# An eight-core embedding tower kernel: two-tile PSUM banks for the first groups, fewer VectorE low parts, a split in two goes, and one event for each later gather

### Which function is being tuned?

```python
e = stack([tbl_f[ids[:, f]] for f in range(39)], axis=1)          # 1024 x 39 x 16, gathered rows
z0 = einsum('bid,bjd->bdij', e, e).reshape(B, 16, 39 * 39)
cur0 = relu(einsum('bdk,kl->bld', z0, W0))                          # L = 128
next_h, direct0 = split(cur0, 2, axis=1)                            # 64 and 64 rows
z1 = einsum('bid,bjd->bdij', e, next_h).reshape(B, 16, 39 * 64)
cur1 = relu(einsum('bdk,kl->bld', z1, W1))
z = sum(concatenate([direct0, cur1], axis=1), axis=-1)
h = relu(concatenate([z, dense_ctx], axis=1) @ W_top1 + b_top1)
h = relu(h @ W_top2 + b_top2)
y = h @ W_top3
```

### What was edited?

Four things are altered. (1) For layer 0 of the two narrow blocks, a group's replicated tiles lie two to a bank, part 0 in banks 0 and 1 and part 1 in banks 2 and 3; such a group waits only for the last product that read its own banks. The first six groups multiply in two pieces, groups 3 and 4 change places in the order, and `FRONT` gives new places to the early replications. (2) Groups 19, 20, 21, 23 and 26 have no low part on VectorE any more, and group 26 none on GpSimd; those tiles are weighed whole. (3) The last block's split is done in two goes: its first three steps after group 21, the other two after group 22. (4) Each gather of the later quarters waits for an event of its own: a count of products, replications or weighings. The constants `SEL_AFTER` and `TOP_AFTER` are the new product counts of the same groups as before.

```diff
@@ -57,7 +57,7 @@
 GROUP = 4
 GROUPS = (
-    (0, 0, 0), (0, 0, 1), (0, 1, 0), (1, 0, 0), (0, 1, 1), (1, 0, 1), (1, 0, 2), (1, 0, 3), (1, 0, 4),
+    (0, 0, 0), (0, 0, 1), (0, 1, 0), (0, 1, 1), (1, 0, 0), (1, 0, 1), (1, 0, 2), (1, 0, 3), (1, 0, 4),
     (1, 1, 0), (1, 1, 1), (1, 1, 2), (0, 2, 0), (0, 2, 1), (1, 1, 3), (1, 1, 4),
     (1, 2, 0), (1, 2, 1), (0, 3, 0), (0, 3, 1), (1, 2, 2), (1, 2, 3), (1, 2, 4),
     (1, 3, 0), (1, 3, 1), (0, 4, 0), (0, 4, 1), (1, 3, 2), (1, 3, 3), (1, 3, 4),
@@ -72,17 +72,40 @@
     return GROUP if layer else min(GROUP, C0 - GROUP * part)
+FIRST_PAIRS = 6
+def banks(g):
+    layer, b, part = GROUPS[g]
+    return 2 * part
+def packed(g):
+    layer, b, _ = GROUPS[g]
+    return layer == 0 and b < HALVES
+def room_after(g):
+    if packed(g):
+        return max((m for m in range(g) if not packed(m) or banks(m) == banks(g)), default=None)
+    return g - 1
 def pieces(g):
     n = tiles_in(g)
-    return [(0, n)] if WIDTH[GROUPS[g][1]] < QCOLS else [(0, 2), (2, n)]
-BY_VECTOR = (12, 13, 17, 18, 19, 20, 21, 23, 24, 25, 26, 27, 28, 29, 30, 33, 34)
+    return [(0, n)] if FIRST_PAIRS <= g and WIDTH[GROUPS[g][1]] < QCOLS else [(0, 2), (2, n)]
+BY_VECTOR = (12, 13, 17, 18, 24, 25, 27, 28, 29, 30, 33, 34)
 POOL_FROM = 20
-POOL_FIRST_LAYER = {25: [(2, 4, "p")], 26: [(2, 3, "p")]}
+POOL_FIRST_LAYER = {25: [(2, 4, "p")]}
 def split_of(g):
@@ -122,21 +145,23 @@
 BANK0, BANK1, BANK_COPY = (0, 1, 0, 2, 0), (2, 3, 1, 3, 1), (2, 3, 1, 0, 2)
-REP_AT = {(2, 0): 2, (2, 1): 3, (3, 1): 4, (11, 0): 12, (12, 1): 13, (12, 3): 14, (13, 2): 15, (14, 2): 16, (15, 3): 17, (17, 0): 18, (18, 0): 19, (18, 3): 20, (19, 2): 21, (24, 3): 26, (25, 2): 27, (22, 3): 24, (23, 3): 25, (20, 2): 22, (21, 2): 23}
-for n in (*range(5, 12), *range(28, N)):
+FRONT = {(1, 2): 2, (2, 0): 3, (3, 1): 4, (4, 1): 5, (5, 0): 6, (5, 3): 7}
+REP_AT = {**FRONT, (11, 0): 12, (12, 1): 13, (12, 3): 14, (13, 2): 15, (14, 2): 16, (15, 3): 17, (17, 0): 18, (18, 0): 19, (18, 3): 20, (19, 2): 21, (24, 3): 26, (25, 2): 27, (22, 3): 24, (23, 3): 25, (20, 2): 22, (21, 2): 23}
+for n in (*range(8, 12), *range(28, N)):
     REP_AT[(n - 2, 1 if n > 15 else 2)] = n
 GATHER_AFTER = (
     (),
-    (1, 2, 3, 4, 4, 5, 6, 7, 8, 9),
-    (10, 11, 11, 12, 13, 14, 14, 15, 16, 17),
-    (19, 20, 21, 22, 23, 24, 25, 26, 27, 28),
+    (("p", 2), ("p", 4), ("p", 5), ("p", 8), ("p", 9), ("p", 11), ("p", 13), ("p", 14), ("p", 15), ("p", 16)),
+    (("p", 17), ("r", 12), ("p", 18), ("r", 13), ("w", 12), ("r", 14), ("r", 15), ("p", 23), ("w", 14), ("r", 17)),
+    (("p", 26), ("w", 16), ("p", 27), ("p", 28), ("p", 29), ("w", 18), ("p", 31), ("r", 21), ("p", 33), ("p", 34)),
 )
-SPLIT_AFTER = {1: 1, 10: 2, 16: 3, 22: 4}
+SPLIT_AFTER = {1: (1, 0, 5), 10: (2, 0, 5), 16: (3, 0, 5), 21: (4, 0, 3), 22: (4, 3, 5)}
 DIRECT_AFTER = {12: 0, 13: 1, 19: 2, 24: 3, 31: 4}
 CUR_AFTER = {14: 0, 18: 1, 25: 2, 32: 3}
 LOW_W1_AFTER = {5: 0, 6: 1, 7: 2, 8: 3, 9: 4}
@@ -146,7 +171,7 @@
 HIGH_W1_AT, HIGH_W0_AT, LOW_W0_AFTER = 5, 8, 11
-SEL_AFTER, TOP_AFTER = 7, 14
+SEL_AFTER, TOP_AFTER = 13, 20
 TOP_LOADS = 2
 TOP_COLS = 2 * H1 + H1 // P * H2 + H2 // P + H1 // P + H2 // P
 TOP_SMALL = tuple((TOP_COLS - a, TOP_COLS - e) for a, e in ((8, 6), (6, 2), (2, 0)))
@@ -247,6 +272,11 @@
         def copies(b):
             return acc[0:K0, BANK_COPY[b], 0:WIDTH[b]]
+        def replicated(g):
+            if packed(g):
+                return rep[:, banks(g):banks(g) + 2, :].rearrange("p k (t c) -> p (k t) c", t=2)
+            return rep[:, :, 0:WIDTH[GROUPS[g][1]]]
         @block.sync
         def _(sp):
             sp.dma_start(rows_sb[:, :, :, :], rows).then_inc(ids_in, 16)
@@ -279,7 +309,8 @@
             for q in range(QUARTERS):
                 for turn in range(PER_LANE):
                     if q:
-                        pool.wait_ge(prod_done, GATHER_AFTER[q][turn])
+                        after, count = GATHER_AFTER[q][turn]
+                        pool.wait_ge({"p": prod_done, "r": rep_done, "w": main_done}[after], count)
                     gather(q, turn)
             for g in range(N):
                 for a, e, kind in split_of(g):
@@ -351,7 +382,8 @@
         @block.vector
         def _(dve):
-            def split(stage):
+            def split(stage, first, end):
                 half = stage < HALVES
                 turns = HALF_TURNS if half else PER_LANE
@@ -359,20 +391,24 @@
                 columns = x_half[:, stage, :] if half else x_parts[:, stage - HALVES, :]
                 whole = rows.rearrange("p f d -> p d f")
                 part = [parts[:, :, i * turns:(i + 1) * turns] for i in range(PARTS)]
-                if stage == 0:
-                    dve.wait_ge(pads_done, 1)
-                dve.wait_ge(rows_in[stage], 16 * turns)
-                if stage:
-                    dve.wait_ge(x_turned, stage)
-                nc.vector.tensor_copy(part[0], whole).then_inc(split_step, 1)
-                dve.wait_ge(split_step, 4 * stage + 1)
-                nc.vector.tensor_tensor(whole, whole, part[0], ALU.subtract).then_inc(split_step, 1)
-                dve.wait_ge(split_step, 4 * stage + 2)
-                nc.vector.tensor_copy(part[1], whole).then_inc(split_step, 1)
-                dve.wait_ge(split_step, 4 * stage + 3)
-                nc.vector.tensor_tensor(part[2], whole, part[1], ALU.subtract).then_inc(split_step, 1)
-                dve.wait_ge(split_step, 4 * stage + 4)
-                nc.vector.transpose(columns, parts[:, :, :].rearrange("p d c -> p (d c)")).then_inc(x_turned, 1)
+                for step in range(first, end):
+                    if step == 0:
+                        if stage == 0:
+                            dve.wait_ge(pads_done, 1)
+                        dve.wait_ge(rows_in[stage], 16 * turns)
+                        if stage:
+                            dve.wait_ge(x_turned, stage)
+                        nc.vector.tensor_copy(part[0], whole).then_inc(split_step, 1)
+                        continue
+                    dve.wait_ge(split_step, 4 * stage + step)
+                    if step == 1:
+                        nc.vector.tensor_tensor(whole, whole, part[0], ALU.subtract).then_inc(split_step, 1)
+                    elif step == 2:
+                        nc.vector.tensor_copy(part[1], whole).then_inc(split_step, 1)
+                    elif step == 3:
+                        nc.vector.tensor_tensor(part[2], whole, part[1], ALU.subtract).then_inc(split_step, 1)
+                    else:
+                        nc.vector.transpose(columns, parts[:, :, :].rearrange("p d c -> p (d c)")).then_inc(x_turned, 1)
             def w1_low_piece(p):
                 dve.wait_ge(w1_high_done, p + 1)
@@ -389,7 +425,7 @@
                     dve.wait_ge(main_done, g - NZ + 1)
                 other = (hidden if layer else x_copies)[0:rows, cols(b)]
                 for a, e in pieces(g):
-                    nc.vector.tensor_tensor(z[0:rows, g % NZ, a:e, 0:width], rep[0:rows, a:e, 0:width],
+                    nc.vector.tensor_tensor(z[0:rows, g % NZ, a:e, 0:width], replicated(g)[0:rows, a:e, :],
                                             over_tiles(other, e - a), ALU.mult).then_inc(prod_done, 1)
             def low(g):
@@ -430,14 +466,14 @@
                                     offsets_sb[:, :, :], ALU.add).then_inc(rows_known, 1)
             dve.wait_ge(w0_in, 16)
             nc.vector.tensor_tensor(w0_sb[:, :, :], w0_sb[:, :, :], w0_t[:, :, :], ALU.add).then_inc(w0_summed, 1)
-            split(0)
+            split(0, 0, 5)
             for g in range(N):
                 product(g)
                 if g:
                     low_folded(g - 1)
                 low(g)
                 if g in SPLIT_AFTER:
-                    split(SPLIT_AFTER[g])
+                    split(*SPLIT_AFTER[g])
                 if g == LOW_W0_AFTER:
                     dve.wait_ge(w0_high_done, 1)
                     nc.vector.tensor_tensor(w0_low[:, :, :], w0_sb[:, :, :], w0_high[:, :, :].bitcast(F32),
@@ -500,13 +536,13 @@
                 layer, b, part = GROUPS[g]
                 if layer == 0 and part == 0:
                     copy(b)
-                if g:
-                    pe.wait_ge(prod_done, products_to(g - 1))
+                if room_after(g) is not None:
+                    pe.wait_ge(prod_done, products_to(room_after(g)))
                 if layer == 0:
                     for j in range(tiles_in(g)):
                         c = GROUP * part + j
                         if b < HALVES:
-                            last = from_half(rep[:, j, 0:WIDTH[b]].rearrange("p (d b) -> p d b", d=D), b, c, P)
+                            last = from_half(replicated(g)[:, j, :].rearrange("p (d b) -> p d b", d=D), b, c, P)
                         else:
                             last = nc.tensor.matmul(rep[:, j, :], sel0_sb[:, c, :], x_parts[:, b - HALVES, :],
```

### What does the profiler show before the change?

How to read it: one execution, slowest core, us unless ns; L and a number is a source line. 1 busy time by engine, 2 the same in 40 slices (tenths; PEclk the granted TensorE clock), 3 DMA queues, 4 the chain that set the end, 5 groups by cost and what they waited for, 6 DMA issues and landing times.

```text
span 140.3 us, 1433 instructions; the slowest of 8 cores (135.9 to 140.3 us)
## 1 busy us (share of the span) xinstructions
PE 126.4 (90%) x535; PEld 73.1 (52%) x535; DVE 103.6 (74%) x125; ACT 44.8 (32%) x72; POOL 72.5 (52%) x59
## 2 busy tenths in 40 slices
PE   5998467889999999969998899799999999999984
PEld 2443155566667735724433456256555555557672
DVE  2035075467889798598989999989999999987050
ACT  3000004705000310504112661474347734444031
POOL 1778232365545577054545974364738746765000
DMA  5875500001300027000000000000000000000000
GB/s 106 235 201 135 175 2 2 2 9 18 113 4 5 2 45 276 3 2 5 4 4 5 7 0 0 0 7 0 0 0 0 0 0 0 5 0 0 0 0 0
DMA packets 2459, 4.82 MB, mean 34 GB/s; under 512 B 910, under 2 KB 1695, under 8 KB 2196
## 3 DMA queue, kind: packets, MB, share of 16 engines
q1 hardware_dynamic: 1172, 4.40, 10.1%
q0 software_dynamic: 1280, 0.33, 3.4%
HBM read 4.73 MB, written 0.00 MB: 34 GB/s over the span
## 4 chain that ended last, share of the span: by engine, by line
PE 50%; DVE 26%; issue 14%; ACT 3%; another core or an unknown queue 2%; POOL 2%; DVEq 0%
PE acc L570 25%; DVE z L392 19%; PE acc L594 5%; PE acc L596 4%; PE acc L595 4%; DVE z_low L400 2%; PE rep L526 2%; PE rep L495 2%; POOL z_low L291 2%; PE rep L472 2%; ACT z_high L309 2%; PE acc L630 1%; PE rep L511 1%; DVE top_dir L415 1%
## 5 line engine op out<-in xcount | busy, mean ns | idle before, releaser
L273 POOL DMA_INDIRECT gathered<-table,rows_at x40 | 40.1, 1003 | 37.6 <-DVE z L392 29.9
L392 DVE TENSOR_TENSOR z<-rep,hidden 128x1024 f32<-128x1024 f32 x40 | 47.3, 1213 | 6.1 <-PE rep L495 3.6
L570 PE MATMUL acc<-z,w_sb 128*128 128x256 f32 (+2 forms) x126 | 43.6, 470 | 0.0
L291 POOL TENSOR_TENSOR z_low<-z,z_high 128x1024 fp32r<-128x1024 f32 (+3 forms) x15 | 32.2, 2146 | 18.7 <-ACT z_high L309 18.5
L309 ACT ACTIVATE z_high<-z 128x512 fp32r<-128x512 f32 (+3 forms) x35 | 26.4, 764 | 41.4 <-DVE z L392 40.7
L570 PEld LDWEIGHTS acc<-z,w_sb 128*128 128x128 f32 (+1 forms) x126 | 22.5, 189 | 9.1 <-issue 5.8
L392 DVE TENSOR_TENSOR z<-rep,x_copies 117x1024 f32<-117x1024 f32 (+2 forms) x16 | 16.9, 1083 | 11.1 <-remote 4.3
L594 PE MATMUL acc<-z_high,w_high 128*128 128x512 f32 (+1 forms) x43 | 23.1, 538 | 0.9 <-POOL z_low L291 0.9
L570 PE MATMUL acc<-z,w_both 117*128 117x256 f32 (+1 forms) x52 | 18.6, 483 | 1.3 <-DVE z L392 1.3
L596 PE MATMUL acc<-z_low,w_high 128*128 128x512 f32 (+1 forms) x43 | 16.9, 394 | 0.0
L595 PE MATMUL acc<-z_high,w_low 128*128 128x512 f32 (+1 forms) x43 | 16.9, 393 | 0.0
(11 more groups left out here) (54 smaller groups left out, 76.7 us busy)
## 6 DMA issues: line engine op xcount, KB each, us to landing
top_sb<-top SPq DMA_DIRECT2D x1, 1028.0 KB
w_sb<-w SPq DMA_DIRECT2D x1, 1024.0 KB
w_both<-w SPq DMA_DIRECT2D x1, 819.0 KB
gathered<-table,rows_at POOLq DMA_INDIRECT x40
sel_half_sb<-sel_half SPq DMA_DIRECT2D x1, 512.0 KB, 4.6
sel_sb<-sel SPq DMA_DIRECT2D x1, 416.0 KB
w_sb<-w SPq DMA_DIRECT2D x1, 256.0 KB
sel_half_sb<-sel_half SPq DMA_DIRECT2D x1, 192.0 KB
```

The lines of the kernel that those rows point to most:

```text
L273: pool.indirect_dma_start(out=gathered[:, q, turn, :], out_offset=None, in_=table, in_offset=bass.IndirectOffsetOnAxis(ap=rows_at[:, q, tu ...
L291: pool.tensor_tensor(z_low[rows, g % NZ, a:e, :], z[rows, g % NZ, a:e, :], z_high[rows, g % NZ, a:e, :].bitcast(F32), ALU.subtract)\
L392: nc.vector.tensor_tensor(z[0:rows, g % NZ, a:e, 0:width], rep[0:rows, a:e, 0:width], over_tiles(other, e - a), ALU.mult).then_inc(prod_do ...
L570: last = nc.tensor.matmul(out, w, z[0:k, slot, j, 0:width], start=(part == 0 and j == whole[0]), stop=(final and not split and j == whole[ ...
```

### What were the times without the change?

| | |
|---|---|
| median of 3 runs | 141.18 us (140.61 to 142.23) |
| profiled execution, its own time | 142.1 us |
| span of its slowest core (core 1) | 140.3 us (all cores 135.9 to 140.3) |
| granted TensorE clock, core 1 | 1.00 of full speed throughout |
| TensorE busy | 126.4 us, 90% |
| VectorE busy | 103.6 us, 74% |
| ScalarE busy | 44.8 us |
| GpSimd busy | 72.5 us |
| chain that ended last | PE 50%, DVE 26%, issue 14% |

### What happened to the run time?

New time over old: 0.9882, so faster.

The changed kernel takes 139.84 us (median of 20 runs, 138.72 to 140.98), the kernel before 141.49 us beside it. The ratio is 0.9882, 95% interval 0.9849 to 0.9914: 1.7 us faster. The forecast was 138.0 us.

A forecast was written before the change was run, and what follows sets the result against it. The prediction took the kernel as bound by TensorE fed by VectorE. From 141.2 us it took 2.3 (front) and 1.5 (middle), added 0.7 (late gathers): 138.1 us; it predicted 138.0 us, range 135.8 to 140.2.

The forecast's parts named there:

- The sign: Whole kernel: faster by over 1% with chance 0.78, within 1% 0.16, slower by over 1% 0.06.
- the front: Kernel start: own banks let groups 1 to 3 replicate early, half products start weighing sooner; 2.3 us gained.
- the low parts: Middle, 60 to 100 us: five leave VectorE (3.4 us), TensorE gets 1.0 us more; 1.5 us net gain taken.
- late gathers: Last gathers of later quarters go off about one product before their split; products may wait, 0.7 us lost in all.
- The strongest way to the other side: All three splits wait 1.5 us or more for late gathers; with 1 us added TensorE work, 141.8 us. No separate chance.

### Why was the prediction wrong?

The forecast was 138.0 us, 2.3% below the 141.2 us of then. Measured were 139.84 us, 1.2% below 141.49 us. The sign and the range held; the size did not. The sum was: 2.3 us gained at the front, 1.5 us from the low parts taken off VectorE, 0.7 us lost to late gathers, and nothing for the last block's split in two goes; it gives 138.1 us.

**The step that failed is the split in two goes, which had no price at all.** It costs about 2.2 us: with the split put back into one go the kernel took 138.22 us, 0.9727 of the kernel before instead of 0.9882. Put alone into the kernel before, the two goes made it slower by 1.8 us (ratio 1.0126). The first go moves two casts of VectorE from behind the product of group 22 (product 22) to ahead of it, where GpSimd makes its low parts. A cast that took 0.28 us took 1.08 us, the other one 2.30 instead of 0.31, each until about 0.15 us after a GpSimd subtraction ended. The distance from product 21 to product 22 grew from 3.9 to 6.1 us on each core, and the lead of 2.2 us that the kernel had there was gone; 1.1 us of it (median of the cores) came back behind product 22, where the moved steps no longer stood. With GpSimd's subtractions of these two groups left out, the casts took 0.28 and 0.30 us, and the kernel 137.42 us, though TensorE had four more tiles to weigh whole.

The Trainium skill, page "SBUF — State Buffer", section "SBUF: two separate sides", says that VectorE and GpSimd share a pair of ports that goes for a whole instruction to the one that starts first, a GpSimd instruction or one of VectorE in its two-port modes or with two SBUF inputs, and that the other one then waits. The trace agrees: casts and subtractions out of SBUF, where the gathered rows, `parts` and `z` lie, were held, while a product, which reads one operand (`rep`) out of PSUM, took 2.36 us for its two pieces beside a 2.38 us subtraction of GpSimd, as everywhere. The kernel before showed it as well: its split had one step of 1.36 us beside a GpSimd subtraction, where the same step took 0.42 us in the other splits, and one low part of 1.69 us where most others took 0.68. Those rows were there to be read, and the sum took VectorE's steps at their usual length wherever they were put.

**A second cost came with it.** TensorE ran dry for 1.87 us, and on five of eight cores its granted clock then fell, from 2.4 to 1.2 GHz (0.88 as the mean from 76 to 90 us). On these cores products 22 and 24 lie 8.8 to 8.9 us apart, on the other three 7.2 us: the fall costs 1.6 to 1.7 us more. With the two goes put alone into the kernel before, TensorE ran dry for 2.8 us and five of eight cores fell again. With the split in one go, or with GpSimd's subtractions left out, the clock was 1.00 in that stretch on all cores. Since the slowest core sets the time, this falls on the metric.

**The front: half of its term, for a reason that the sum did not have.** 2.3 us were forecast for the banks, the order and the half products. These alone gave 0.8%, 1.1 us. On the four cores of one die VectorE stood at the product of group 6, on three of them for 1.6 to 1.9 us, for a replication that TensorE had finished by its record: the semaphore by which TensorE tells VectorE of it stepped 0.9 to 1.9 us late. On the other four cores product 12 came 27.1 to 28.2 us after product 0, where it had been 29.5 to 31.3 us, so without the stand the term is about right.

**The gathers: the wrong sign.** The new events were to cost 0.7 us through rows that land late. Such waits exist (0.72 us ahead of the third split, 0.20 us ahead of the fourth), but TensorE was busy 16.0 of 16 us from 30 to 46 us all the same, and from product 12 to 34 the new events cost 0.1 us. Instead the events gained 1.3 us beside the front (0.9922 to 0.9832) and 1.7 points of the ratio in the kernel with one go (0.9899 to 0.9727): with them no core stood at product 6. Front and events together gave 2.4 us, where the sum had 1.6.

**The low parts: nearly right.** 1.5 us were forecast for the five low parts taken from VectorE against six tiles weighed whole on TensorE. Beside the new gather events they moved the ratio from 0.9832 to 0.9727, 1.5 us, and beside the old ones from 0.9922 to 0.9899, 0.3 us; the intervals overlap both times. The time from product 12 to product 34 on a core, which scatters by 0.2 us only, became 1.15 us shorter in both pairs, and that is the better number.

Together, on 141.5 us: front 1.1, events 1.3, low parts 1.5 gained, two goes 2.2 lost, 1.7 us net. These are the steps of one chain of ratios, so they add up by construction, and each is uncertain by half a per cent or more. Without the two goes the kernel would have stood at about 137.6 us, and the sum at 138.1 would have looked right with one term of the wrong sign.

The strongest way to the other side, three splits behind late gathers by 1.5 us each, did not come: no wait for gathered rows in the changed kernel was over 0.8 us.

What stays open is why the semaphore of the replication steps late. Other events for the gathers ended it at product 6, as measured, but the same run of gathers 0.27 us apart left other cores alone. The kernel before had it there too, in small: 0.25 to 0.38 us late on three cores, where the other steps that the trace kept come 0.03 us behind the matmul. And it is not gone from the changed kernel: on one of its cores the step for product 1 comes 2.45 us late, and on one core of the kernel before that for product 0 comes 2.88 us late. Such waits ahead of products 0 and 1 add to what a single core's time says of the front.

### What carries over to other kernels?

An instruction of VectorE that reads and writes only SBUF has to be priced by what GpSimd does beside it, not by its mean: look for the longest of its kind in the trace, and see which GpSimd row it overlaps. Moving such work ahead of a product that feeds TensorE puts that whole wait on the path; behind the product it may cost nothing. A pause of TensorE of about 2 us in a full stretch can cost nearly as much again by the clock, and a metric that is set by the slowest of eight cores takes the worst draw. Where the medians of two kernels lie within their noise, take the distance between two instructions on each core: it repeated to 0.2 us on nearly all cores here and gave 1.15 us twice where the ratios gave 1.5 and 0.3. And where the profile names nobody that an engine waits for, look up when the awaited semaphore stepped.

### What did the runs show of the hardware that was not expected?

- A VectorE cast of 160 columns, 0.28 us by itself, took up to 2.48 us beside GpSimd subtractions and ended 0.14 to 0.17 us behind one of them. Products out of PSUM were not held.
- After an idle stretch of TensorE of 1.87 us in otherwise full work, five of eight cores went to the lower of the two clock levels: four matmuls took 3.36 us instead of 1.88 us. The other three did not, in the same execution, and ran 1.6 us ahead.
- The semaphore step of a TensorE matmul, which comes 0.02 to 0.03 us behind its recorded end as a rule, came 0.9 to 1.9 us behind it in two kernels, each time on the four cores of one die and not on the other four, and VectorE stood for it. Other start times of the indirect DMAs ended that at the place in question (8 of 16 cores over two kernels against 0 of 32 over four). The cause was not found.
